# New order behind the Newton rounds, exchanged operands and a turning product in a ViT layer

## The edit

Six things are changed, all behind the rounds, except for one activation and one constant that are made earlier. (1) Attention and down-projection exchange their operands: `v` and `w2` (64 columns) are the stationary ones, the mixed or hidden rows (119) stream, and even and odd heads or experts write to partitions 0 to 63 and 64 to 127 of a PSUM bank. ScalarE copies the turned result to SBUF, and a further product with two stacked unit matrices (`twice`) adds the halves and turns them back. (2) Two PSUM banks take turns for attention. (3) Other banks are reassigned. (4) VectorE and ScalarE finish the spreading of tiles 0 to 2 and their mixes first; tiles 3 and 4 follow later. (5) The down-projection runs two tiles behind the up-projection. (6) The small Gelu activation that stood behind the rounds stands ahead of them, and a stream of filler matmuls is cut from 6 to 3.

```diff
-        def B_MIX(t): return (0, 1, 7, 4, 0)[t]
-        def B_FFN(t): return t % 2
-        B_ATT, B_MISC, B_UP, B_PICK = 2, 3, 4, 6
+        def B_MIX(t): return (0, 1, 7, 6, 0)[t]
+        def B_ATT(t): return 2 + t % 2
+        def B_FFN(t): return 3 if t == TILES - 1 else 0
+        AT_TURNED = 128
+        B_MISC, B_UP, B_PICK = 1, 4, 6
...
+            nc.scalar.activation(warm[:, :], exponent[:, :], ACT.Gelu)
...
-            first_x(1, done + 2)
-            spread_x(0, total + 1)
-            first_x(2, done + 3)
-            spread_x(1, total + 2)
-            first_x(3, done + 4)
-            spread_x(2, total + 3)
+            for t in range(1, TILES - 1):
+                first_x(t, done + t + 1)
+                spread_x(t - 1, total + t)
+            first_x(4, done + 5)
             spread_mix(0)
-            first_x(4, done + 5)
             spread_mix(1)
-            spread_x(3, total + 4)
-            spread_mix(2)
-            spread_x(4, total + 5)
...
+            def ffnT_out(t):
+                p = t % 2
+                act.wait_ge(ffnT_done, t + 1)
+                if t >= 2:
+                    act.wait_ge(ffn_done, t - 1)
+                nc.scalar.copy(ffnT[:, p, 0:R[t]], bank(B_FFN(t), 2 * D, R[t])).then_inc(ffnT_ready, 1)
+
+            def attT_out(t):
+                p = t % 2
+                act.wait_ge(attT_done, t + 1)
+                if t >= 2:
+                    act.wait_ge(att_done, t - 1)
+                nc.scalar.copy(attT[:, p, 0:R[t]], bank(B_ATT(t), 2 * D, R[t])).then_inc(attT_ready, 1)
+
...
-            nc.scalar.activation(warm[:, :], exponent[:, :], ACT.Gelu)
+            attT_out(0)
+            spread_mix(2)
+            spread_x(3, total + 4)
+            spread_x(4, total + 5)
+            attT_out(1)
+            attT_out(2)
+            z_out(0)
             spread_mix(3)
-            z_out(0)
+            gelu(0, 0)
+            pick_out(0)
+            gelu(0, 1)
+            z_out(1)
+            gelu(1, 0)
+            attT_out(3)
+            pick_out(1)
             spread_mix(4)
-            for t in range(TILES):
+            z_out(2)
+            gelu(1, 1)
+            ffnT_out(0)
+            attT_out(4)
+            for t in range(2, TILES):
                 gelu(t, 0)
                 pick_out(t)
-                gelu(t, 1)
                 if t + 1 < TILES:
                     z_out(t + 1)
+                gelu(t, 1)
+                ffnT_out(t - 1)
+            ffnT_out(TILES - 1)
...
+                tt(twice[:, :], ident[:, 0:D], ident[:, D:], ALU.add).then_inc(setup_done, 1)
...
-            second_x(0, total + 1)
             spread_q(TILES - 1, total)
-            second_x(1, total + 2)
-            spread_x(0, total + 1)
-            second_x(2, total + 3)
-            spread_x(1, total + 2)
+            for t in range(3):
+                second_x(t, total + t + 1)
+                spread_x(t, total + t + 1)
             second_x(3, total + 4)
-            spread_x(2, total + 3)
             mix_out(0)
             spread_mix(0)
-            second_x(4, total + 5)
             mix_out(1)
             spread_mix(1)
-            spread_x(3, total + 4)
+            second_x(4, total + 5)
             mix_out(2)
             spread_mix(2)
-            spread_x(4, total + 5)
...
-                tt(h2[r, t, :], base[r, t, :], bank(B_ATT, R[t], D), ALU.add).then_inc(h2_read, 1)
+                tt(h2[r, t, :], base[r, t, :], ps[r, B_ATT(t), AT_TURNED:AT_TURNED + D], ALU.add).then_inc(h2_read, 1)
...
             attention_out(0)
+            spread_x(3, total + 4)
             normalise_h2(0)
+            spread_x(4, total + 5)
+            attention_out(1)
             mix_out(3)
+            choose(0)
+            normalise_h2(1)
+            attention_out(2)
             spread_mix(3)
-            attention_out(1)
-            normalise_h2(1)
+            choose(1)
+            pick_hidden(0, 0)
+            normalise_h2(2)
             mix_out(4)
+            pick_hidden(0, 1)
             spread_mix(4)
-            for t in range(TILES):
-                choose(t)
-                if t + 2 < TILES:
-                    attention_out(t + 2)
-                    normalise_h2(t + 2)
-                pick_hidden(t, 0)
-                pick_hidden(t, 1)
-                result(t)
+            attention_out(3)
+            choose(2)
+            normalise_h2(3)
+            pick_hidden(1, 0)
+            result(0)
+            pick_hidden(1, 1)
+            attention_out(4)
+            choose(3)
+            normalise_h2(4)
+            pick_hidden(2, 0)
+            result(1)
+            pick_hidden(2, 1)
+            choose(4)
+            pick_hidden(3, 0)
+            pick_hidden(3, 1)
+            result(2)
+            pick_hidden(4, 0)
+            pick_hidden(4, 1)
+            result(3)
+            result(4)
...
-            stream(6, B_ATT)
+            stream(3, B_ATT(0))

             def attention(t):
                 r = slice(0, R[t])
                 pe.wait_ge(mixbd_ready, t + 1)
                 pe.wait_ge(mixbd_act_ready, t + 1)
-                if t >= 1:
-                    pe.wait_ge(h2_read, t)
-                for k in range(HEADS):
-                    last = mm(bank(B_ATT, R[t], D), mixbd[r, t, k, 0:R[t]], v[r, t, k * D:(k + 1) * D],
-                              start=(k == 0), stop=(k == HEADS - 1))
-                last.then_inc(att_done, 1)
+                if t >= 2:
+                    pe.wait_ge(h2_read, t - 1)
+                low, high = ps[0:D, B_ATT(t), 0:R[t]], ps[D:2 * D, B_ATT(t), 0:R[t]]
+                for k in range(0, HEADS, 2):
+                    mm(low, v[r, t, k * D:(k + 1) * D], mixbd[r, t, k, 0:R[t]], start=(k == 0), stop=(k == HEADS - 2))
+                    last = mm(high, v[r, t, (k + 1) * D:(k + 2) * D], mixbd[r, t, k + 1, 0:R[t]],
+                              start=(k == 0), stop=(k == HEADS - 2))
+                last.then_inc(attT_done, 1)
+
+            def turn_attention(t):
+                pe.wait_ge(attT_ready, t + 1)
+                mm(ps[0:R[t], B_ATT(t), AT_TURNED:AT_TURNED + D], attT[:, t % 2, 0:R[t]], twice[:, :], start=True, stop=True
+                   ).then_inc(att_done, 1)
...
             def picks(t):
+                if t == 0:
+                    pe.wait_ge(mix_ready, 4)
...
             def down(t):

-                out = bank(B_FFN(t), R[t], D)
                 if t == 0:
                     pe.wait_ge(mix_ready, TILES)
+                elif t + 1 < TILES:
+                    pe.wait_ge(res_ready, t)
                 pe.wait_ge(pickT_ready, 2 * t + 2)
-                mm(out, pickT[:, t % 2, 0:R[t]], b2[:, :], start=True, stop=False)
-                for k in range(EXPERTS):
-                    if k % 4 == 0:
-                        pe.wait_ge(hidm_ready, 2 * t + k // 4 + 1)
-                    last = mm(out, hidm[:, t % 2, k, 0:R[t]], w2[:, k, :], start=False, stop=(k == EXPERTS - 1))
-                last.then_inc(ffn_done, 1)
+                pe.wait_ge(hidm_ready, 2 * t + 1)
+                low, high = ps[0:D, B_FFN(t), 0:R[t]], ps[D:2 * D, B_FFN(t), 0:R[t]]
+                mm(low, b2[:, :], pickT[:, t % 2, 0:R[t]], start=True, stop=False)
+                for k in range(0, EXPERTS, 2):
+                    if k == 4:
+                        pe.wait_ge(hidm_ready, 2 * t + 2)
+                    mm(low, w2[:, k, :], hidm[:, t % 2, k, 0:R[t]], start=False, stop=(k == 6))
+                    last = mm(high, w2[:, k + 1, :], hidm[:, t % 2, k + 1, 0:R[t]], start=(k == 0), stop=(k == 6))
+                last.then_inc(ffnT_done, 1)
+
+            def add_halves(t):
+                pe.wait_ge(ffnT_ready, t + 1)
+                mm(ps[0:R[t], B_FFN(t), AT_TURNED:AT_TURNED + D], ffnT[:, t % 2, 0:R[t]], twice[:, :], start=True, stop=True
+                   ).then_inc(ffn_done, 1)

             attention(0)
+            turn_attention(0)
+            attention(1)
+            attention(2)
+            turn_attention(1)
             mix_of(3)
-            attention(1)
             turn_z(0)
+            turn_attention(2)
             mix_of(4)
+            gates(0)
             for t in range(TILES):
-                gates(t)
-                if t + 2 < TILES:
-                    attention(t + 2)
+                if t >= 2:
+                    down(t - 2)
+                if t == 2:
+                    attention(4)
                 up(t, 0)
+                if t == 1:
+                    attention(3)
+                if t >= 2:
+                    add_halves(t - 2)
                 turn_picks(t)
                 up(t, 1)
+                if t == 2:
+                    turn_attention(4)
+                if t + 1 < TILES:
+                    turn_z(t + 1)
+                if t == 1:
+                    turn_attention(3)
                 picks(t)
                 if t + 1 < TILES:
-                    turn_z(t + 1)
-                down(t)
```

(44 more changed lines are left out.)

## The program it belongs to

```python
h = einsum(patches(x), W_tok) + b_tok                # 32 images, 16 tokens, 64 wide
# attention on layernorm(layernorm(h)); 8 heads of 32; sequence padded with 112 rows to 128
attn1, attn2, attn3 = softmax(q @ k_l.T), softmax(q_l @ k_l.T), softmax(q_l @ k.T)
z = attn2.T / (col * row)
for _ in range(6):                                    # Newton rounds for the pseudo-inverse
    az = attn2 @ z
    z = 0.25 * z @ (13 * I - az @ (15 * I - az @ (7 * I - az)))
out = (attn1 @ z) @ (attn3 @ v) + conv(v, res_kernel)
h = h + layernorm(h) + out @ w_out + b_out
# feed-forward on z = layernorm(h): the 2 best of 8 experts by the gate scores
mask = one_hot(top_k(z @ Wg + bg, 2)).sum(-2)
hid = gelu(einsum('td,edh->teh', z, W1) + b1)         # hidden width 128
h = h + einsum('ted,te->td', einsum('teh,ehd->ted', hid, W2) + b2, mask)
```

## The kernel as it stood

| | us |
|---|---|
| median of 3 runs (160.13 to 160.17) | 160.16 |
| the profiled execution | 158.94 |
| its span in the profile | 157.1 |
| TensorE busy (matmul) | 144.3 |
| TensorE weight loads | 124.5 |
| VectorE busy | 121.7 |
| ScalarE busy | 100.3 |

### Profiler output for the unedited kernel

One profiled execution on the slowest core, in us unless ns is written; L12 is line 12 of the kernel. 1 busy time (PEld: TensorE's weight loads), 2 busy tenths in 40 slices (PEclk: granted clock), 3 DMA queues, 4 the chain that ended last, 5 costly groups with the idle time before them and its releaser, 6 DMA issues.

```text
span 157.1 us, 6798 instructions
## 1 busy us (share of the span) xinstructions
PE 144.3 (92%) x2881; PEld 124.5 (79%) x2881; DVE 121.7 (77%) x337; ACT 100.3 (64%) x294; POOL 20.2 (13%) x43
## 2 busy tenths in 40 slices
PE   6989978989999799999999999999868999999884
PEld 2648636666555699999999999999758998898783
DVE  0146999996986999999999999999897725654532
ACT  2426184674743999999999999999778121403411
POOL 7975403330000000000000000000001110101000
PEclk9999999999999969999999999999996559999999
DMA  5991000000000000000000000000000000000000
GB/s 159 370 285 26 0 6 0 0 6 0 0 4 0 4 4 4 4 4 4 0 0 0 0 0 0 0 6 4 4 0 2 4 0 4 4 12 0 8 8 9
DMA packets 2321, 3.71 MB, mean 24 GB/s; under 512 B 902, under 2 KB 1277, under 8 KB 2302
## 3 DMA queue, kind: packets, MB, share of 16 engines
q1 hardware_dynamic: 1808, 2.63, 5.7%
q10 hardware_dynamic: 494, 0.80, 1.4%
HBM read 3.30 MB, written 0.14 MB: 22 GB/s over the span
## 4 chain that ended last, share of the span: by engine, by line
DVE 51%; PE 27%; issue 11%; POOL 6%; ACT 4%; DVEq 0%; POOLq 0%
DVE bd L261 12%; DVE qbd L261 10%; PE ps L1120 6%; PE ps L1146 6%; PE ps L1175 6%; DVE x L717 5%; DVE q L727 5%; DVE score L631 2%; PE ps L945 2%; DVE hidm L842 2%; PE ps L897 1%; POOL kT L310 1%; DVE xc L618 1%; POOL bd L310 1%; POOL rstd L315 1%
## 5 line engine op out<-in xcount | busy, mean ns | idle before, releaser
L410 ACT ACTIVATE bd<-x,cst 119x272 f16<-119x272 f16 (+1 forms) x63 | 30.8, 533 | 0.7 <-DVE x L711 0.2
L261 DVE TENSOR_TENSOR bd<-x,blocks 119x1360 f16<-119x1360 f16 (+1 forms) x35 | 29.6, 845 | 0.0
L1055 PE MATMUL ps<-q,qbd 119*128 119x34 f16 (+1 forms) x960 | 29.0, 178 | 0.0
L1055 PE MATMUL ps<-x,bd 119*128 119x34 f16 (+1 forms) x960 | 27.8, 180 | 0.9 <-DVE bd L261 0.9
L1055 PEld LDWEIGHTS ps<-x,bd 119*128 119x128 f16 (+1 forms) x960 | 27.3, 97 | 1.3 <-DVE bd L261 1.2
L1055 PEld LDWEIGHTS ps<-q,qbd 119*128 119x128 f16 (+1 forms) x960 | 27.5, 96 | 0.0
L410 ACT ACTIVATE qbd<-q,cst 119x272 f16<-119x272 f16 (+1 forms) x54 | 26.4, 533 | 0.3
L261 DVE TENSOR_TENSOR qbd<-q,blocks 119x1360 f16<-119x1360 f16 (+1 forms) x30 | 25.4, 845 | 0.0
L543 ACT ACTIVATE hid<-ps 128x476 f32<-128x476 f32 (+1 forms) x10 | 5.3, 534 | 21.2 <-PE ps L1146 21.2
L351 POOL TENSOR_TENSOR rstd<-powarg,exponent 119x1 f32<-119x1 f32 (+1 forms) x5 | 2.8, 551 | 106.0 <-DVE powarg L810 106.0
L1040 PE MATMUL ps<-units,times 119*128 119x170 f16 (+1 forms) x60 | 14.2, 237 | 0.2 <-DVE x L711 0.2
(11 more groups left out here) (134 smaller groups left out, 245.2 us busy)
## 6 DMA issues: line engine op xcount, KB each, us to landing
x_sb<-x_l_dram SPq DMA_DIRECT2D x4, 357.0 KB, 5.5
p<-p_dram SPq DMA_DIRECT2D x2, 256.0 KB, 8.5
p<-p_dram ACTq DMA_DIRECT2D x1, 320.0 KB, 6.9
cst<-cst_dram ACTq DMA_DIRECT2D x1, 303.5 KB, 4.0
x_sb<-x_l_dram SPq DMA_DIRECT2D x1, 204.0 KB, 7.5
p<-p_dram SPq DMA_DIRECT2D x1, 192.0 KB, 2.6
p<-p_dram ACTq DMA_DIRECT2D x1, 130.5 KB, 5.5
out_dram<-res SPq DMA_DIRECT2D x4, 29.8 KB
```

What stands on the lines that cost most here:

```text
L261: return engine_tt(dst[r, t, :, :, 0:n * ROWS].rearrange("p s h (g c) -> p (s h) g c", c=ROWS), src[r, t].rearrange("p s h c -> p (s h) c" ...
L410: last = nc.scalar.activation(dst[r, t, :, :, ROWS * g:ROWS * g + ROWS].rearrange("p s h c -> p (s h) c"), src[r, t].rearrange("p s h c -> ...
L1055: last = mm(out, spread_parts[r, t, i, k, :], parts[r, t, :, k, :], start=False, stop=(k == HEADS - 1 and i + j == 2))
```

## On the chip

New time over old: 0.9344, so faster.

The changed kernel takes 149.68 us (median of 4 runs, 148.16 to 149.86) against 160.14 us for the kernel before in the same comparison: a ratio of 0.9344, with an interval of 0.9278 to 0.9411. That is 10.5 us less, and less than the lower end of the forecast range.

A forecast was written before the change was run, and what follows sets the result against it. Behind the Newton rounds TensorE was taken to set the end once the feed-forward loop runs, with VectorE filling short gaps on the chain. 160.2 - 4.0 - 4.0 + 0.8 + 2.0 = 155.0 us, range 151.0 to 159.0.

The forecast's parts named there:

- The start: Early behind the Newton rounds: VectorE does spreading, attention output and first choices in series while TensorE idles, 2.0 us more.
- The clock: TensorE's low-clock stretch, 0.50 from 122 to 124 us: the new start has such gaps too, so neither lost nor gained.
- The waits: Down-projection two tiles behind up-projection: hides the product with the choice and the wait before the last turned picks, 4.0 us saved.
- The products: Attention and down-projection with exchanged operands: 8.0 us saved, 2.7 us returned by turning products, about 4.0 us stay.
- halves that overlap: Exchanged operands in alternate array halves: about 60 ns a record, 1.0 us a product; chance 7 in 10.
- the copy and turn at the end: At the kernel's end: a copy, a turn and their handovers cost 0.8 us.
- The way to slower: Halves do not overlap and waits on ScalarE copies prolong the low clock by 10 us: about 162 us; slower 0.09.

## Review

### Why the prediction failed in size

The main cause of the measured 10.5 us is the new order of the work behind the Newton rounds. With the low clock taken out on both sides, by filler matmuls whose results nobody uses, the kernel takes 156.77 us in the old order and 150.93 us in the new one with the old operands: 5.8 us. The exchanged operands bring 2.8 us more, and the clock 1.9 us net. The ladder, each kernel measured against the one above it; all but the first and the last kept the mean clock at 0.98 or more in every execution:

| kernel | median us | step by medians | step by ratios |
|---|---|---|---|
| before | 160.14 | | |
| before, 15 filler matmuls in TensorE's gaps | 156.77 | 3.4 clock | 2.8 |
| new start, two attention banks, no lag, old operands, filler 6 | 154.39 | 2.4 start | 2.7 |
| down-projection two tiles behind | 150.93 | 3.5 lag | 2.9 |
| exchanged operands | 148.18 | 2.8 operands | 2.9 |
| filler 3 instead of 6: the change | 149.68 | -1.5 clock | -0.8 |

The last column takes each kernel's recorded ratio to the kernel before in its own comparison, times 160.14 us.

The forecast was 155.0 us with a range of 151.0 to 159.0; its direction was right and the change about half of what was measured. Its terms were 4.0 us saved by products, 4.0 us by the lag, 0.8 us lost at the end, 2.0 us lost at the start, and nothing for the clock. Point by point:

- The start. This is the step that failed most. The forecast put it at 2.0 us more, because VectorE would spread, take in the attention output and choose in series while TensorE idles. With the new start and the two attention banks, and the old operands and no lag, the kernel took 154.39 us, against 156.77 us in the old order at the same clock: 2.4 us less. That is an error of 4.4 us, and alone it takes the forecast to 150.6 us, under its range. The series exists: in the changed kernel the chain of waits lies on VectorE and GpSimd from 112.3 us to the first choice at 122.2 us. But the old order has the same series, and a longer one: its first choice ends at 125.5 us, at 122.3 us in the new order at the same clock. VectorE there reads tile 0's attention only behind the spreading of tiles 3 and 4, and normalises tile 1 and does tile 4's mix before tile 0's choice; in the kernel before, TensorE waited 1.1 us for that reading with tile 1's attention. In the new order the first up-projection starts 3.1 us earlier. The forecast counted the new series as a cost and set nothing against it for the old one that it replaces.
- The clock. It said that the new start has such gaps too, so that the low stretch is neither lost nor gained. This failed too, by 1.9 us. Before, TensorE was busy 0.56 of 2 us from 116 us, and then ran at a granted clock of 0.50 (1.2 GHz in place of 2.4) to about 129 us; one attention took 3.44 us there and 1.85 us with filler in the gaps. With 15 filler matmuls in the kernel before, and nothing else, the time fell by 3.4 us. In the profiled execution of the changed kernel two attention products fill that stretch and the clock stays at 1.00. It does not in all: four of its six executions had mean clocks of 0.977 to 0.988, against 0.944 to 0.968 before. Nor does the new order hold the clock by itself: with the old operands and as little filler it took 150.48 to 157.38 us, at mean clocks from 1.00 down to 0.956.
- The waits. The lag was to save 4.0 us by hiding the product with the choice and the choice. With VectorE's and ScalarE's lists set to match it saved 3.5 us (154.39 to 150.93), so the mechanism is right and the size near. In the kernel before, a lag of one tile alone, at the low clock, saved only 1.5 us.
- The products. 16 records took 1.03 us, as the 1.0 us of the forecast for halves that overlap. The net of 4.0 us for products and turns, less 0.8 us for the copy and turn at the end, came out as 2.8 us in place of 3.2. Two traces at filler 3 with the new operands and filler 6 with the old ones, at mean clocks of 0.997 and 0.989, show where. Tile 0's choice reaches TensorE at 122.24 us with the new operands and at 122.27 us with the old ones, so the first three attentions bring nothing: VectorE's series, and not TensorE, sets the time there. From tile 1's to tile 2's up-projection 1.7 us are gained (two attentions and one down-projection), then 0.58 us in each of two tiles. At the end some 0.6 us are lost again, since the copies and turns of the last two tiles, 0.75 and 0.63 us, have little left to hide behind; the forecast had counted one.
- The way to slower, halves that do not overlap and waits for the ScalarE copies, did not come in the changed kernel. In the old order half of it does: the exchanged operands alone made the kernel 1.1% slower, with 3.3 us of waits for copies. What the operands are worth depends on the order around them.

What stays open: the start, the two attention banks and the other banks were not parted. Most executions of the kernel before lie in two groups, near 159.0 us and from 159.7 us up, and not by the mean clock; no run explains this. Where the clock falls in the changed kernel's executions at 0.977 is not known, as the one that was traced kept it. Only the step of the start lies within one comparison; the others are taken across comparisons, in which the kernel before took 159.4 to 160.3 us, and medians and ratios part by up to 0.7 us. So the order of lag, operands and clock in size is not settled, but the share of the order, 5.6 to 5.8 us, is about the same either way.

### What to carry to other kernels

Before you charge a new order for work that another engine does in series, follow the same series in the old order: here VectorE's was 3.2 us longer there, and a term of +2.0 us came out as -2.4 us. Where TensorE's rows show a fall of the clock behind a gap, price both levels of the same matmul from the trace, and ask of any reorder what it does to the gap. Filler matmuls in waits that are there anyway show what the clock is worth, some 3 us here, once all the gaps are filled; ten of them only moved the fall. Here shorter products paid only where the chain stays on TensorE: put consumers one or two tiles behind first, then shorten. When executions of one kernel scatter by per cent, list the mean clock beside each time before comparing two kernels.

### What the runs showed of the hardware

- The granted clock fell to 0.50 after windows in which TensorE was busy 0.56, 0.97 and 1.27 of 2 us, and held behind others of 1.34 and 1.32 us (the changed kernel, 112 to 116 us) and even of 1.27 us (110 to 112 us, in the same execution in which it fell behind 1.27 us from 114 us). The same kernel falls in one execution and not in the next: 150.48 us at a mean clock of 1.00 and 157.38 us at 0.956. More filler can move the fall to a later gap instead of ending it.
- 32-bit matmuls with 64 stationary columns each, whose outputs go to partitions 0 to 63 and 64 to 127 in turn, start every 50 ns at 119 streamed columns, against 105 to 116 ns for those with 119 stationary columns and 64 streamed.
